# VectorE takes the residual sum ahead of its relus, and two late transpositions move behind matmuls of the read

**Profile.** One profiled execution on the slowest core, in us unless ns is written; L12 is line 12 of the kernel. 1 busy time (PEld: TensorE's weight loads), 2 busy tenths in 40 slices (PEclk: granted clock), 3 DMA queues, 4 the chain that ended last, 5 costly groups with the idle time before them and its releaser, 6 DMA issues.

```text
span 322.9 us, 5891 instructions; the slowest of 8 cores (318.4 to 322.9 us)
## 1 busy us (share of the span) xinstructions
PE 301.3 (93%) x2053; PEld 150.5 (47%) x2053; DVE 155.8 (48%) x372; ACT 152.8 (47%) x329; POOL 18.7 (6%) x35
## 2 busy tenths in 40 slices
PE   2789999999999999999999999999999999999950
PEld 0134444444457446445454555554554555555430
DVE  1243333343010003446657866855655676666775
ACT  3367000000422230634767687577556676766554
POOL 0005960000000000000000000000000000000000
PEclk9978999999999989999999999999999999999985
DMA  7999999999600692000000321320331231110114
GB/s 159 294 354 275 145 160 176 159 151 169 104 2 2 165 298 93 0 0 2 1 2 0 131 72 61 132 98 33 132 97 75 92 130 61 66 38 37 66 67 195
DMA packets 16254, 34.67 MB, mean 107 GB/s; under 512 B 2465, under 2 KB 4513, under 8 KB 16226
## 3 DMA queue, kind: packets, MB, share of 16 engines
q1 hardware_dynamic: 10016, 25.44, 23.6%
q0 software_dynamic: 6208, 8.86, 18.9%
q10 hardware_dynamic: 2, 0.00, 0.0%
HBM read 34.76 MB, written 8.39 MB: 134 GB/s over the span
## 4 chain that ended last, share of the span: by engine, by line
PE 87%; DVE 4%; DMA 3%; issue 2%; SPq 2%; ACT 1%; DVEq 0%; ACTq 0%
PE ps L541 17%; PE ps L235 17%; PE ps L585 17%; PE ps L557 13%; PE ps L278 9%; PE ps L358 5%; DMA P_sb<-xt 3%; PE ps L605 2%; PE ps L615 2%; PE ps L371 1%; SPq L476 1%; PE ps L569 1%; PE ps L573 1%; DVE xs_sb L736 1%; SPq L478 1%
## 5 line engine op out<-in xcount | busy, mean ns | idle before, releaser
L235 PE MATMUL ps<-wv_sb,xT_sb 128*128 128x512 bf16 x256 | 61.3, 402 | 4.3 <-DVE xT_sb L390 3.2
L585 PE MATMUL ps<-V_sb,P_sb 128*128 128x512 bf16 x272 | 64.6, 379 | 0.0
L541 PE MATMUL ps<-xT_sb,Kp_sb 128*128 128x512 bf16 (+3 forms) x320 | 62.1, 347 | 0.0
L235 PEld LDWEIGHTS ps<-wv_sb,xT_sb 128*128 128x128 bf16 x256 | 25.4, 101 | 40.6 <-issue 17.3
L557 PE MATMUL ps<-xT_sb,B_sb 128*128 128x512 bf16 x192 | 43.4, 379 | 0.4 <-DVE xs_sb L736 0.3
L541 PEld LDWEIGHTS ps<-xT_sb,Kp_sb 128*128 128x128 bf16 x320 | 29.2, 98 | 27.4 <-issue 0.7
L932 ACT ACTIVATE HT_sb<-ps,b1x_sb,w1c_sb 128x128 bf16<-128x128 f32 x80 | 29.8, 463 | 22.4 <-PE ps L599 22.4
L585 PEld LDWEIGHTS ps<-V_sb,P_sb 128*128 128x128 bf16 x272 | 25.5, 98 | 27.2
L467 ACT ACTIVATE B_sb<-ps 128x1024 bf16<-128x1024 f32 x8 | 7.9, 1028 | 62.8 <-PE ps L278 62.8
L396 DVE TENSOR_TENSOR V_sb<-ps,bvb_sb 128x512 bf16<-128x512 f32 x32 | 19.9, 684 | 33.9 <-PE ps L235 33.9
L885 ACT ACTIVATE P_sb<-ps,eb_sb 128x1024 bf16<-128x1024 f32 (+7 forms) x24 | 20.8, 865 | 19.1 <-DVE eb_sb L702 19.0
(11 more groups left out here) (110 smaller groups left out, 247.7 us busy)
## 6 DMA issues: line engine op xcount, KB each, us to landing
xs_sb<-x SPq DMA_DIRECT2D x16, 512.0 KB, 4.8
z<-xs_sb SPq DMA_DIRECT2D x15, 512.0 KB, 2.7
Kp_sb<-wv SPq DMA_DIRECT2D x16, 256.0 KB, 9.1
P_sb<-xt SPq DMA_DIRECT2D x16, 256.0 KB, 9.6
xT_sb<-xt POOLq DMA_DIRECT2D x8, 256.0 KB, 12.3
wkT_sb<-wkT POOLq DMA_DIRECT2D x8, 256.0 KB, 23.6
wqT_sb<-wqT POOLq DMA_DIRECT2D x8, 256.0 KB, 24.7
P_sb<-wvT POOLq DMA_DIRECT2D x1, 2048.0 KB, 44.4
```

The source lines that it names most:

```text
L235: return t.matmul(ps[:, k * 1024 + vt * 512:k * 1024 + vt * 512 + 512], xT[:, kc * T + tt * 128:kc * T + tt * 128 + 128], wv[:, kc * D + v ...
L541: ins = t.matmul(ps[:, BASE[k] + s0:BASE[k] + s0 + sw], Kp[:, kc * T + jc * 128:kc * T + jc * 128 + 128], xT[:, kc * T + i0 + s0:kc * T + ...
L585: ins = t.matmul(ps[:, k * 1024 + vt * 512:k * 1024 + vt * 512 + 512], P[:, o:o + 128], V[:, jc * VS + vt * 512:jc * VS + vt * 512 + 512], ...
```

**Starting point.**

| what | value |
|---|---|
| time, median of 3 runs (lowest to highest) | 321.47 us (321.42 to 323.07) |
| the profiled execution's own time, and its span | 324.47 us, 322.9 us |
| spans of the 8 cores | 318.4 to 322.9 us |
| granted TensorE clock, cores 0 to 3 / 4 to 7 (medians) | 0.982 / 0.970 of full speed |
| busy: TensorE matmul, VectorE, ScalarE | 93%, 48%, 47% of the span |
| chain that ended last | TensorE 87%, VectorE 4%, DMA 3%, ScalarE 1% |

**Computes.**

```python
# per core: x is (2048, 1024), f32
q, k, v = x @ Wq + bq, x @ Wk + bk, x @ Wv + bv
logits = q @ k.T                              # entries j > i masked to -inf
probs = softmax(logits, axis=0) / 32          # over the queries i (axis 1 of the batched array)
x1 = layernorm(x + (x + probs @ v))
s = x1 @ Win + bin                            # 64 columns
h = relu(s[..., None] * W1 + b1)              # 64 x 16
g = einsum('tmh,mh->tm', h, W2) + b2
z = layernorm(x1 + (g @ Wout + bout))
```

**Patch.** In steps 2 to 11 VectorE takes `resid(s - 2)` ahead of `vrelu(s - 3)`; before, it came behind it. `resid` waits for the end of the second read half, `vrelu` for the transposition that TensorE issues after it. In steps 13 and 14 `ffn_t(s - 2)` moves behind 1 and 2 matmuls of the second read half; before, it stood ahead of all of them. The same work is done.

```diff
-TQ = {12: 0, 13: 0, 14: 0, 15: 2, 16: 5}
+TQ = {12: 0, 13: 1, 14: 2, 15: 2, 16: 5}
...
             for s in range(LATE):
+                if s >= 2:
+                    resid(s - 2)
                 if s >= 3:
                     vrelu(s - 3)
-                if s >= 2:
-                    resid(s - 2)
                 if s >= 4:
                     zpre(s - 4)
                 smax(s, 0)
```

**Effect.** New time over old: 0.9968, so close to no change.

| | before | after |
|---|---|---|
| time, median of 22 runs each | 321.43 us | 320.84 us |
| ratio after / before | | 0.9968, 95% interval 0.9955 to 0.9981 |
| span of the slowest core in the profiled execution | 322.9 us | 318.7 us |
| spans of the 8 cores | 318.4 to 322.9 us | 317.7 to 318.7 us |

The change makes the kernel a little faster: 1.03 us by the ratio (321.43 × 0.0032), between 0.6 and 1.4 us. The ratio is taken from executions in which no die ran at a clearly lower granted clock (two of after, of 334.79 and 348.63 us, are left out), and it is not the quotient of the two medians, 0.9982.

What follows compares the result with a forecast made beforehand. TensorE, busy for 93% of the span, was taken to set the time. Waits of 0.3 us at the last K' unit and 0.4 us at a late transposition summed to 0.7 us saved: 320.8 us, 8 times in 10 between 320.0 and 322.0.

Steps and rivals of the forecast that it cites:

- The K' unit of step 11: Last K' unit, at 253.85 us: the residual sum put first removes TensorE's listed 0.28 us wait, worth 0.3 us.
- The transposition of step 14: Late transposition at 286.27 us: two matmuls put ahead fill its wait for VectorE's scaling, 0.24 us listed, worth 0.4 us.
- the transposition of step 13: The other moved transposition, near 277.5 us: it hardly waited, so moving it is worth 0 to 0.1 us.
- In the other steps with a K' unit an earlier sum buys nothing: K' units before the last: TensorE shows no such wait there, so an earlier residual sum gains nothing.
- the chances: Whole kernel: faster by over 0.5% 0.06, within 0.5% 0.88, slower by over 0.5% 0.06.
- The way to a slower kernel: Relus' consumers or accumulator-freeing sums wait 0.3 to 0.5 us in some five steps: 323.3 us; slower by over 0.5%: 0.06.

**Why the prediction was right, and where it fell short.**

- **The main cause.** TensorE bounds the steps over blocks of 128 tokens, and the change took away three short stands of it: 0.23 us in step 7, 0.45 us in step 11, and 0.45 us at the late transpositions of steps 13 and 14. Together they are the 1.1 us by which its run from the transposition of step 2 to the last one got shorter (154.87 to 153.73 us on one core, and the same within 0.05 us on all eight); by the times it is 1.03 us (0.6 to 1.4). No engine's work was saved. A kernel in which only the residual sum of step 11 went first shortened this run by 0.45 us, one in which only the two transpositions moved by 0.46 us, and one in which the sum went first in steps 2 to 10 by 0.23 us; the three add up to the whole (1.14 us).

- **The K' unit of step 11: right, one size too small.** A K' unit is a group of 16 matmuls, one per step up to step 11, into one of three large accumulators. The prediction said that the one of step 11 waits for an accumulator which the residual sum reads, that the sum, put ahead of the relus, could use the time in which VectorE stood for the transposition, and that the listed wait of 0.28 us would go. It is that wait: with the sum one place further back in step 11 TensorE stood 1.86 us there, and the kernel took 322.91 us instead of 321.39. But its price was 0.45 us, not 0.3. The listed idle counts from the modelled end of the matmul before, and an undisturbed group starts some 0.16 us ahead of that end. The prediction allowed for this at the transposition of step 14 (0.24 listed, 0.4 charged) and forgot it here.

- **The transposition of step 14: right.** Two matmuls of the read put ahead of it, 0.4 us of work, were to fill its wait for VectorE's scaling, and the relus behind were still to be ready for their consumer. Both happened: the three steps from 12 to 15 took 25.83 instead of 26.28 us, 0.45 us less. That is the 0.4 us forecast there and 0.06 us of the 0 to 0.1 us given to the transposition of step 13, whose start had been 0.12 us behind that of the matmul ahead of it, where 0.06 us is usual.

- **"In the other steps with a K' unit an earlier sum buys nothing": wrong by 0.23 us.** The step of the argument that failed is "TensorE shows no such wait there". In step 7 the K' unit takes the accumulator that the second sum of an older block (line 775) reads. VectorE stood 0.65 us for the transposition at the head of that step; with the residual sum first it worked through that time, and the second sum, still third in the order, came 0.68 us earlier (2.19 instead of 2.87 us behind that transposition). With the residual sum first in step 7 alone, this step fell from 12.09 to 11.87 us; with the second sum put behind a maximum in step 7, TensorE stood 2.55 us at this K' unit, with line 775 named. Before the change the loss was hidden: the K' unit started 0.15 us behind the end of the second sum, as the one of step 11 did behind the residual sum, but only 0.06 us after the modelled end of the scores, and a start 0.16 us before it is the undisturbed one, so no idle entry was printed.

- **Why the list of waits missed it.** Undisturbed groups of matmuls of 512 columns overlap by 0.16 us in the rows, so that a loss of 0.22 us left a gap of only 0.06 us and no idle entry. The Trainium skill says in "Perfetto Trace Analysis", section "Tensor Engine Instruction (MATMUL, LD_WEIGHTS)", that the profiler estimates a matmul's end from its size and a delay and does not observe it. The overlap agrees with that as far as the traces show.

- **The sum and the chances.** 0.7 us were forecast, against 1.14 us in the trace: the 0.3 us of step 11 were too small by 0.15, and the 0.06 us of step 13 and the 0.23 us of step 7 were not in the sum. That the forecast of 320.8 us stands so near the measured median of 320.84 is luck: by the ratio, −0.32%, the better measure of the change, it would be 320.4 us. The way to a slower kernel, later relus that make TensorE wait for them, did not show: no wait for relus was added, and no stretch between transpositions that kept their place got longer.

- **What is still there.** In step 13 the scores start 0.03 us after the modelled end of the read ahead of them (270.99 against 268.42 + 2.54 us in the trace after; 271.38 against 268.80 + 2.54 before, 0.04 us), again about 0.2 us behind an undisturbed start. They reuse the accumulator of the second sum, whose row in the trace after, beside that of the scores, is this:

```profile
269.56 1.28 DVE L775 SCALAR_TENSOR_TENSOR xs_sb<-xs_sb,rstd_sb,ps 128x1024 f32<-128x1024 f32 x1
...
270.99 1.46 PE L541 MATMUL ps<-xT_sb,Kp_sb 128*128 128x384 bf16 x8
```

The sum ends at 270.84 us, 0.15 us before the scores, the same distance as at the two K' units. The change left this as it was; that it can be filled was not tried.

**What to carry to other kernels.**

Where one engine runs without a break, look for gains in the starts of its instructions, not only in the list of its waits: compare the start of each group with the start that it has when nothing holds it, because a loss below the usual overlap leaves no idle entry and a listed one is understated by that overlap. When two pieces of work stand in order on a helper engine, put first the one whose input is ready first, above all if it frees an accumulator; and follow the order further, since what stands third also comes earlier. Small effects that times can barely tell apart (0.2 us of 321) are told by a stretch between two like instructions, which agreed on core 3 within 0.03 us from kernel to kernel wherever nothing in it was changed.

**What the runs showed of the hardware that was not expected.**

A stand of TensorE (a time in which it waits) can cost more than its length. In the kernel with the second sum put later in step 7, all eight cores stood 2.55 us ahead of one K' unit. On three of them (1, 5 and 7) the 16 matmuls behind took 3.61 us as usual; on the other five they took 5.29 or 5.30 us. Stretches of core 3 (us, busy us of TensorE, weight loads, VectorE, ScalarE and GpSimd with counts, then the granted clock as a share of 2.4 GHz, DMA share and GB/s):

```profile
204.90:207.45 2.55, 0.00 (x1) 0.04 (x2) 2.34 (x5) 1.77 (x5) 0.00 (x0) 1.00 0.00 0
207.45:209.00 1.55, 1.55 (x5) 0.61 (x6) 1.04 (x5) 1.24 (x2) 0.00 (x0) 0.57 0.00 0
209.00:211.00 2.00, 2.00 (x6) 0.68 (x5) 0.81 (x1) 1.03 (x5) 0.00 (x0) 0.50 0.00 0
211.00:213.00 2.00, 2.00 (x10) 0.91 (x9) 0.00 (x0) 0.16 (x1) 0.00 (x0) 0.98 0.65 262
```

The granted clock was at its upper level, 2.4 GHz, up to the end of the stand, fell to 0.50 (1.2 GHz) just behind it although TensorE was at work again, and was back at 0.98 in the stretch from 211.00 us. The five cores lost 1.69 us more by it (5.30 − 3.61). The Trainium skill says in "TensorE: Matmul & The Clock Gate", section "HAM oscillation — how this bites in real kernels", that waits between batches of matmuls can throw the array back to half its clock; these five cores agree. What set the five apart from the three was not found; it does not seem to be the core as such, since core 4, with 323.8 us and a mean clock of 0.978 here, had 322.1 us and 0.984 in another execution of the same kernel. Behind the 1.86 us stand of the kernel with the residual sum put later in step 11, the 16 matmuls took 3.61 us on all eight cores. The stands that the change itself removed, below half a microsecond each, show nothing of the kind.
